# Another table of planned times for the operations of a three-layer decoder kernel

## What was changed

No operation is added or taken away. `PERIOD`, `TIMES`, `SHIFTS` (for items 0, 1, 2, 15, 16, 31, 32, 46, 47), `PIECE_TIMES` (loading and splitting of later weights) and `BIAS_TIMES` (`bo`, the product of the value bias with the output weights on TensorE, and `bor`, its addition on VectorE) get other numbers; banks and buffers are assigned anew from them. The core of the diff, with the first layer's table and the shifts of the first three items:

```diff
-PERIOD = [16.58, 18.31, 28.89]
+PERIOD = [16.65, 18.91, 28.45]
...
-    {"q": [-39.27], "qe": [-37.98], "qh": [-35.99], "qr": [-29.5], "qm": [-26.35], "ql": [-24.01], "qs": [-39.72,
-     -37.97, -36.09], "k": [-40.09], "ke": [-39.54], "kh": [-38.6], "kr": [-36.83], "km": [-26.91], "kl":
-     [-26.08], "ks": [-42.64, -37.29, -36.71], "v": [-17.82], "s1": [-20.14, -20.07, -14.75, -13.23, -12.61,
-     -10.8, -9.36, -7.79], "max": [-16.52, -16.19, -14.42, -10.05, -9.85, -8.63, -7.08, -6.7], "nm": [-5.97],
-     "maxt": [-4.17], "mt": [-4.84], "ml": [-16.39], "s2": [0.99, 1.53, 2.5, 3.12, 4.08, 5.78, 6.36, 7.84],
-     "exp": [2.37, 2.41, 3.13, 3.47, 4.85, 7.52, 8.58, 8.78], "pv": [7.15, 12.5], "za": [9.45, 13.08], "zT":
-     [12.28, 15.61], "z": [14.14, 17.3], "in": [-77.97], "xr": [-26.0], "xh": [-44.9], "xl": [-42.0], "res":
-     [-0.91], "zt": [18.55], "zh": [19.09], "zl": [20.94], "out": [21.46], "sum": [25.73], "rs": [30.72], "norm":
-     [32.01], "causal": [3.67, 3.86, 4.72, 4.78, 8.02, 11.27, 11.6, 12.09], "va": [-17.17]},
+    {"q": [-39.5], "qe": [-36.65], "qh": [-35.05], "qr": [-30.39], "qm": [-27.24], "ql": [-26.79], "qs": [-38.33,
+     -37.33, -36.39], "k": [-40.3], "ke": [-39.83], "kh": [-37.9], "kr": [-36.62], "km": [-28.89], "kl":
+     [-26.77], "ks": [-41.38, -38.22, -36.49], "v": [-18.37], "s1": [-19.01, -18.85, -16.17, -14.89, -14.28,
+     -12.56, -11.54, -9.79], "max": [-18.49, -17.34, -15.94, -13.41, -12.86, -10.49, -10.28, -10.17], "nm":
+     [-8.9], "maxt": [-4.6], "mt": [-4.17], "ml": [-12.39], "s2": [-0.54, -0.47, 1.4, 2.22, 3.01, 4.72, 7.05,
+     7.09], "exp": [1.29, 1.74, 3.09, 3.51, 7.42, 7.74, 9.02, 9.04], "pv": [6.14, 13.71], "za": [8.44, 14.64],
+     "zT": [12.62, 15.53], "z": [13.83, 16.38], "in": [-79.26], "xr": [-22.8], "xh": [-45.5], "xl": [-44.2],
+     "res": [0.75], "zt": [17.78], "zh": [19.11], "zl": [19.42], "out": [20.26], "sum": [27.01], "rs": [30.9],
+     "norm": [33.1], "causal": [3.14, 4.3, 5.5, 6.05, 7.5, 7.59, 9.11, 10.11], "va": [-16.07]},
...
-    0: {"causal": -0.03, "exp": -0.46, "in": -0.01, "k": -1.32, "ke": -6.69, "kh": 0.48, "kl": 2.99, "km": 1.61, "kr": -4.64, "ks": 0.04, "max": -1.38, "maxt": -1.24, "ml": 1.46, "nm": 1.89, "norm": -0.31, "out": 0.55, "pv": 0.26, "q": -0.33, "qe": 3.87, "qh": 3.06, "ql": 0.08, "qm": 0.02, "qr": -0.5, "qs": -1.34, "res": -0.07, "rs": -0.02, "s1": -0.72, "s2": 0.47, "sum": -0.24, "v": -8.39, "va": 1.57, "xh": 3.32, "xl": 2.72, "xr": -0.96, "z": -0.07, "zT": -1.68, "zh": 0.53, "zl": -0.06, "zt": 1.22},
-    1: {"causal": -0.38, "exp": 0.63, "in": 3.98, "ke": 0.4, "kl": 0.58, "km": 0.61, "kr": 9.06, "ks": -1.35, "max": -0.31, "maxt": -1.81, "ml": 0.15, "mt": 0.26, "nm": -0.17, "norm": 0.13, "out": 0.15, "pv": 0.08, "q": 0.15, "qe": -0.02, "qh": 1.76, "ql": 1.5, "qm": -0.95, "qr": 3.84, "qs": 0.98, "res": 1.34, "rs": -1.2, "s1": -0.67, "s2": 0.7, "sum": -0.93, "v": -0.26, "xh": -1.56, "xr": 0.6, "z": -0.25, "zT": -0.12, "za": 0.03, "zh": -0.79, "zl": -0.37, "zt": -0.11},
-    2: {"exp": -0.7, "in": 0.58, "k": -9.27, "ke": -1.51, "kh": -1.55, "kl": 2.34, "km": -11.72, "kr": 0.83, "ks": 0.35, "max": 0.31, "maxt": -0.23, "ml": -0.29, "mt": -0.1, "nm": 2.11, "norm": -0.61, "pv": 0.32, "q": -0.15, "qe": 0.81, "qh": 0.73, "ql": 0.29, "qm": -0.29, "qr": -0.52, "qs": 2.16, "res": 1.18, "rs": 0.91, "s1": 0.2, "s2": 0.24, "sum": 0.21, "v": -0.13, "va": 10.42, "xl": -9.11, "xr": 0.04, "za": 0.57, "zh": 0.07, "zl": -0.2, "zt": 0.39},
+    0: {"causal": 1.01, "exp": -0.55, "in": 3.2, "k": -0.04, "ke": 1.22, "kh": 0.04, "kl": -0.2, "km": 0.62, "kr": -3.16, "ks": 1.64, "ml": -0.02, "mt": 0.48, "nm": -0.28, "norm": -0.04, "out": 2.69, "pv": 1.59, "qe": -1.09, "qh": 0.87, "ql": 9.5, "qm": -0.79, "qr": 1.08, "qs": 0.66, "res": -0.07, "s1": 3.97, "s2": 1.63, "sum": -0.2, "v": -1.44, "va": 0.3, "xh": -0.69, "xl": -0.04, "xr": 1.07, "z": 0.22, "zT": 2.59, "za": 0.94, "zh": 0.5, "zt": 1.81},
+    1: {"causal": 0.43, "exp": 0.18, "in": -3.98, "k": -3.56, "ke": -0.42, "kl": -2.1, "km": 0.58, "kr": 3.84, "ks": -6.32, "max": -0.56, "maxt": -0.36, "ml": -3.76, "mt": 1.14, "nm": -0.72, "norm": 0.06, "pv": 0.54, "q": 3.43, "qe": -1.23, "qh": -0.19, "ql": -0.61, "qm": 0.15, "qr": 0.09, "qs": -6.67, "res": 0.65, "rs": 0.32, "s1": 1.95, "s2": 2.4, "sum": 0.66, "v": -2.75, "va": 0.84, "xh": 0.4, "xl": 1.52, "xr": -3.28, "z": 0.68, "zT": 0.33, "zh": -0.94, "zl": -1.83, "zt": -0.15},
+    2: {"causal": 0.39, "exp": -0.52, "in": 1.8, "k": -8.41, "ke": 2.19, "kh": 0.74, "kl": 1.91, "km": -3.76, "kr": 2.26, "ks": 2.68, "max": 0.26, "maxt": 0.15, "ml": -2.05, "mt": 0.47, "nm": 1.46, "norm": -0.1, "out": 0.17, "q": 0.55, "qe": 1.72, "qh": 1.45, "ql": 1.86, "qm": -2.53, "qr": -3.35, "qs": -0.06, "rs": 0.81, "s1": 2.44, "sum": 1.32, "v": 2.21, "va": -0.93, "xh": -12.35, "xl": -9.54, "z": 0.68, "zT": -0.27, "za": 0.18, "zh": 0.13, "zl": -1.74},
...
-BIAS_TIMES = [(-36.51, -3.51), (134.24, 143.56)]
+BIAS_TIMES = [(-27.38, -57.89), (133.26, 140.23)]
```

More of the change, by code:

```diff
@@ L60 @@
 RB_COLS = 2 * D + E
-PERIOD = [16.58, 18.31, 28.89]
+PERIOD = [16.65, 18.91, 28.45]
 TIMES = [
[21 rows of a table removed]
[L88 to L95, removed]
[8 rows of a table added]
+     "norm": [33.1], "causal": [3.14, 4.3, 5.5, 6.05, 7.5, 7.59, 9.11, 10.11], "va": [-16.07]},
[12 rows of a table added]
+     -23.67, -19.94, -18.8, -15.5, -15.16, -10.78, -9.61], "max": [-23.51, -22.57, -19.37, -17.73, -14.15,
[3 rows of a table added]
+     [-57.01], "xl": [-54.92], "gexp": [-27.59], "gtop": [-20.22], "gateT": [-18.57], "cbt": [-17.56], "bias":
+     [-10.15], "eb": [-8.19], "expert": [-7.18, -6.96, -2.93, 1.62, 4.99, 9.63, 10.59, 16.61], "combine": [-4.99,
+     -3.31, -0.01, 5.74, 7.07, 13.0, 13.47, 20.05], "zadd": [30.71, 32.62], "stat": [43.49], "rs": [54.69],
+     "norm": [53.16], "store": [110.95]},
 ]
 SHIFTS = {
[9 rows of a table removed]
[9 rows of a table added]
 }
 PIECES = ["qk1", "vo1", "qk2", "vg2", "e0", "e1", "e2", "e3"]
-PIECE_TIMES = [(2.66, 41.04, 44.25), (42.91, 75.59, 78.22), (83.74, 108.08, 112.42), (113.82, 132.86, 144.04), (141.3, 174.57, 179.3), (169.82, 207.21, 211.26), (260.47, 275.88, 300.34), (313.27, 332.29, 336.11)]
-BIAS_TIMES = [(-36.51, -3.51), (134.24, 143.56)]
+PIECE_TIMES = [(-8.49, 40.1, 47.02), (43.97, 76.14, 80.28), (71.5, 90.0, 111.17), (112.45, 133.83, 143.74), (140.64, 174.8, 178.0), (177.55, 192.88, 213.63), (266.43, 287.47, 303.57), (323.0, 337.9, 343.55)]
+BIAS_TIMES = [(-27.38, -57.89), (133.26, 140.23)]
 def starts():
```

## The computation

```python
x = _layernorm(x + attn(x))                  # qkv, 16 heads of 16, causal softmax, projection
x = _layernorm(x + xattn(x, ctx, ctx, mask)) # q from x, k and v from ctx, masked softmax, projection
x = _layernorm(x + ffn(x))                   # unmasked attention without projection
                                             # + top-2 of 8 experts, each x @ W[e] + b[e]
```

## Where the time went without the edit

| | before |
|---|---|
| device time, median of 3 | 900.43 us (898.69 to 901.26) |
| profiled execution | 899.34 us |
| its span | 897.5 us |
| TensorE (PE) busy | 868.2 us, 97% |
| VectorE (DVE) busy | 751.5 us, 84% |
| ScalarE (ACT) busy | 587.0 us, 65% |
| GpSimd (POOL) busy | 417.1 us, 46% |
| mean granted TensorE clock | 0.993 of full speed |

### Profiler output for the unedited kernel

The page is one execution under the profiler, slowest core; times in us unless marked ns, Lnnn a source line. Parts: engine busy times, 40 slices in busy tenths (PEclk is TensorE's granted clock), DMA queues, the critical chain, the costliest instruction groups (busy, mean ns, idle before and its releaser), DMA issues.

```text
span 897.5 us, 28533 instructions
## 1 busy us (share of the span) xinstructions
PE 868.2 (97%) x10018; PEld 747.9 (83%) x10018; DVE 751.5 (84%) x3509; ACT 587.0 (65%) x1211; POOL 417.1 (46%) x588
## 2 busy tenths in 40 slices
PE   7899999999999999999999999999999999999996
PEld 4688888888888898989888888888888888888874
DVE  3679887888888989888887888888888888888895
ACT  3678888788878878787878754454444444554533
POOL 7588888888874545454444321212222222222201
PEclk9899999999999999999999999999999999999998
DMA  5666566555544555444443221233333333333111
GB/s 176 166 178 174 147 175 167 151 164 153 146 121 126 138 129 138 115 131 121 125 115 102 68 75 54 65 84 84 84 84 84 84 85 84 84 84 83 47 51 37
DMA packets 98269, 100.58 MB, mean 112 GB/s; under 512 B 10705, under 2 KB 90705, under 8 KB 98129
## 3 DMA queue, kind: packets, MB, share of 16 engines
q1 hardware_dynamic: 98128, 98.77, 40.0%
HBM read 18.25 MB, written 4.19 MB: 25 GB/s over the span
## 4 chain that ended last, share of the span: by engine, by line
PE 86%; issue 7%; ACT 2%; POOL 2%; DVE 1%; DMA 1%; SPq 1%; ACTq 0%; POOLq 0%; DVEq 0%
PE work L512 45%; PE work L655 10%; PE max_scores L609 9%; PE scores L632 9%; PE work L664 4%; PE scores L635 3%; PE work L673 2%; PE work L537 2%; ACT attn L815 1%; PE work L518 1%; SPq L439 1%; PE work L620 1%; DMA q_stack<-neg_max_t 1%; PE max_scores L612 0%; DVE max_scores L982 0%
## 5 line engine op out<-in xcount | busy, mean ns | idle before, releaser
L815 ACT ACTIVATE attn<-scores 128x512 f32<-128x512 f32 x384 | 218.3, 597 | 112.2 <-PE scores L632 87.4
L982 DVE CUSTOM_DVE_ANT_0 max_scores<-max_scores,mask_qk 128x128 f32<-128x128 f32 x872 | 223.1, 324 | 28.8 <-PE max_scores L609 27.9
L1098 POOL TENSOR_TENSOR k_full<-k_full,k_parts 128x512 f32<-128x512 f32 x48 | 57.5, 1198 | 241.7 <-ACT k_parts L773 241.6
L609 PE MATMUL max_scores<-k_stack,q_stack 126*128 126x128 bf16 x1536 | 139.2, 221 | 10.7 <-DMA k_stack<-k_parts 5.7
L632 PE MATMUL scores<-q_stack,k_stack 128*128 128x128 bf16 x1536 | 138.7, 220 | 1.7 <-DMA q_stack<-neg_max_t 0.5
L1057 DVE SCALAR_TENSOR_TENSOR x_all<-work,combine,x_all 128x256 f32<-128x256 f32 x256 | 122.8, 481 | 10.2 <-PE work L512 5.3
L985 DVE TENSOR_REDUCE neg_max<-max_scores 128x4 f32<-128x512 f32 x166 | 110.5, 682 | 23.4 <-PE max_scores L609 20.1
L609 PEld LDWEIGHTS max_scores<-k_stack,q_stack 126*128 126x128 bf16 x1536 | 98.7, 98 | 36.9 <-issue 19.9
L982 DVE DVE_READ_ACCUMULATOR2_ANT neg_max<- 128x1 f32 x872 | 123.2, 141 | 0.0
L512 PE MATMUL work<-split_hi,w_hi 128*128 128x256 f32 x384 | 117.2, 305 | 0.9 <-DVE split_lo L884 0.8
L632 PEld LDWEIGHTS scores<-q_stack,k_stack 128*128 128x128 bf16 x1536 | 95.0, 98 | 25.8 <-issue 12.9
(11 more groups left out here) (126 smaller groups left out, 2030.1 us busy)
## 6 DMA issues: line engine op xcount, KB each, us to landing
k_stack<-k_parts SPq DMA_DIRECT2D x288, 128.0 KB, 2.5
q_stack<-q_parts SPq DMA_DIRECT2D x288, 128.0 KB, 2.5
in_t<-in_xt SPq DMA_DIRECT2D x16, 256.0 KB, 3.2
x_all<-in_x SPq DMA_DIRECT2D x16, 256.0 KB, 4.0
in_t<-in_ct SPq DMA_DIRECT2D x16, 256.0 KB, 3.4
out<-x_all SPq DMA_DIRECT2D x16, 256.0 KB, 2.4
stage<-in_e SPq DMA_DIRECT2D x4, 512.0 KB, 5.0
stage<-in_qk SPq DMA_DIRECT2D x2, 512.0 KB, 3.3
```

The source lines that it names most:

```text
L609: mm = pe.matmul(dst[:, b, h2, :], head(QS, n, 2 * p + h2, b, ROWS), head(KS, n, 2 * p + h2, b, ROWS), start=(b + h2 == 0), stop=(b + h2 = ...
L815: act.activation(attn("exp", n, p)[:, :, :], SS[g % 2][:, :, :, :].rearrange("k b h q -> k (b h) q"), ACT.Exp).then_inc(probs_done, 1)
L982: ins = dve.tensor_tensor_reduce(scores, scores, MQ[l][:, :], -1.0, HUGE, ALU.add, ALU.min, NM[n % 2][:, b, h:h + 1])
L1098: pool.tensor_tensor(FULL[x][:, :, :], FULL[x][:, :, :], PART[x][:, 0, :, :], ALU.subtract).then_inc(rest_done[x], 1)
```

## Timing with the edit

Change in run time: -1.0%.

| | before | after |
|---|---|---|
| first chip, median of 6 each | 900.30 us | 890.63 us (888.93 to 893.21) |
| ratio, 95% interval | | 0.9899 (0.9878 to 0.9919) |
| second chip | 897.87 us | 892.64 us, ratio 0.9929 (0.9910 to 0.9948) |
| third chip | 900.62 us | 892.30 us, ratio 0.9910 (0.9883 to 0.9937) |
| profiled execution, first chip | 899.34 us, span 897.5 | 893.21 us, span 891.4 |

The gain is real: 9.1 us by the ratio on the first chip, 6.4 and 8.1 us on two others, for 0.3% of 900 us, 2.7 us, as the bound of "no change".

A forecast was written before the change was run, and what follows sets the result against it. TensorE was taken to bound the kernel nearly everywhere, leaving only idle time to gain: 2.5 us first score, 1.5 us keys, 1.5 us clock, summing to 5.5, plus about 0.5 elsewhere. Forecast 894.4 us, range 889.5 to 899.0.

The forecast's parts named there:

- The clearing: Start-up, GpSimd: lowest key part goes ahead of it, stacks land about 3 us sooner, first score at 22.4 instead of 24.9 us.
- The new wait: Start-up: keys of item 1 precede values of item 0, need a split ending at 16.5 us; TensorE idles about 1.8 us.
- the bias sum ahead of the split: Start-up, ahead of the split for item 1's keys: costs little.
- Filling with the keys of item 2: Start-up: these keys now precede the score pieces and fill the gap's rest; 1.5 us of full-speed work already done.
- Half clock: 15 to 30 us, clock 0.82: the smaller gap should spare part of the lower-clock stretch, some 1.5 us.
- The layers and seams: First layer, seams and end: small differences of both signs, about 0.5 us gained.
- the middle has nothing to give: Middle layers: no gain; from 290 to 520 us TensorE idles 0.7 us.
- a new order can't shorten its work: TensorE, whole kernel: reordering can cut only its idle time, mainly in start-up, first layer and behind the last matmuls.
- The way to the other side: First two layers: reader too close behind producer, 0.3 us in each of 32 items, 9.6 us, about 904 us; slower 0.09.

## Afterwards

### Why the prediction was right, and where its steps were off

The forecast was 894.4 us, 6.0 us under before, in a range from 889.5 to 899.0. The kernel took 890.6 us, 9.1 us less by the ratio; 6.4 and 8.1 us less on two other chips. Direction and range held, for reasons that are partly others than those named.

**Main cause.** No single cause carries the gain. The largest part that an experiment isolates is the place of GpSimd's clearing of the third stacks, behind item 0's lowest key part instead of ahead of it. Moved alone in the old kernel it gave 2.2 us (ratio 0.9976, 0.9963 to 0.9989), part of it by less time at half clock (3.4 instead of 6.8 us in its trace). Put back in the changed kernel it left 4.5 us of gain where the changed kernel has 6.4 to 9.1. The rest, from the traces: 1.6 us at the seam of the first two layers, 1.1 us in the third layer, 0.2 us at the end in the profiled execution and 1.1 us or more in four of seven traces of the new order, less half-clock time in most executions by their mean clocks, and 0.8 us lost between items 17 and 33.

**The clearing.** Forecast: the stacks land 3 us sooner, and with the wait for item 1's split the first score piece starts at 22.4 instead of 24.9 us. The order was read rightly, the start was not: it came at 25.4 us. The lead showed behind it, as the keys of item 2 were already done and the eight score pieces then ran on; at the values of item 0 it was 2.7 us. Only 1.4 us of that is the new table's: the rest came with a full clock 1.9 us earlier in the warm-up, which a kernel with the old order up to item 14 had as well, with its values of item 0 at 41.3 us.

**The new wait, sized too small.** Forecast 1.8 us ahead of the keys of item 1; the traces have 3.2, 3.0 and 4.7 us. The forecast took both ends from the old trace. In the profiled execution TensorE was free 0.9 us earlier, by the sooner full clock in its warm-up, and the split of item 1 on VectorE ended at 17.0 instead of 16.5 us. VectorE's operations are slower beside GpSimd's subtractions: a cast of 128x256 took 1.09 instead of 0.29 us, a two-input operation 1.26 instead of 0.42. That comes with the early start and not with the new order: with the old order up to item 14 and the first three-pass matmul at 9.0 us two such operations took 1.26 and 1.28 us, yet the split took 0.68 us and ended at 15.9. What the new order adds is the bias sum ahead of the split, 0.41 us, which the forecast held to cost little, and a split that then falls beside GpSimd's subtraction for the lowest key part, 1.29 us. The Trainium skill, GPSIMD Engine Reference, section Specifications, says that GpSimd's memory interfaces are shared with VectorE and that instructions with two inputs in that memory contend. By that page the two-input operation should suffer, and the trace agrees (1.26 for 0.42 us).

**Filling with the keys of item 2.** Forecast 1.5 us. In the old kernel, moving these keys along with the clearing gave 2.1 us, no more than the clearing alone: they waited 3.51 us for their split, which ScalarE made at 21.9 us. In the new table they don't wait, as the split moved to 15.8 us. The forecast credited the move of the matmuls and did not name the move of the split without which they wait. What the keys are worth in the new table was not measured alone.

**Half clock, sized too small in the median, wrong in the profiled pair.** Forecast 1.5 us saved. The profiled execution of after saved none: 6.8 us at half clock, as before, only earlier. But of six executions on that chip three had a mean clock of 0.997 and spans of 887.1 to 888.5 us, against 891.4 us at 0.993, so 3 to 4 us less. 0.004 of 890 us is 3.6 us of full-speed time, about what 6.8 us at half clock cost (3.4). On the third chip the mean clock went from 0.991 (median) to 0.9945, 3.1 us by the same reckoning. That the spared half clock explains why the median gained 3 us more than the profiled pair is drawn from these clocks and spans and is not shown: no trace of a 0.997 execution was taken, on the second chip four executions at one clock, 0.995, differ by 3.7 us in span, and part of the 3 us can be the late score piece of the last items, whose wait of 0.75 to 1.04 us the profiled execution has and four of seven traces of the new order have not. The Trainium skill, TensorE: Matmul & The Clock Gate, section "What's actually happening", has two speeds of the array, 1.2 and 2.4 GHz; the clock records here show only 0.5 and 1.0 of full speed.

**The layers and seams.** Forecast 0.5 us in all, and that the middle has nothing to give, as TensorE doesn't idle there. The seam of the first two layers gave 1.6 us: between the values of items 14 and 17 TensorE's idle time fell from 2.2 to 1.0 us, the wait of 1.24 us for the maxima to 0.20 and one of 0.36 us for a stack to nothing. The forecast had looked at busy time in long windows, not at single waits. And "a new order can't shorten its work" was the step that failed outright: in the third layer TensorE has no idle time in either kernel, yet the item takes 23.69 instead of 23.80 us. That this pace follows the table is shown, since a kernel with the old table in that layer keeps 23.80 and two with the new one have 23.69. What accounts for the size is how kinds of matmul alternate. Where a float32 matmul of 256 columns or more follows a bf16 one of 128, 0.055 us are lost, and ten items have 70 such places before and 50 after: 20 of them are 1.1 us, and 1.07 us were gained. In the second layer the number went the other way, from 9 to 20 in ten items, 0.6 us, and the pace from 15.37 to 15.44 us per item (items 19 to 29), 0.7 us. No run changed the number of these places alone, so this is an account from the rows and not an experiment.

**The way to the other side** (0.3 us of new waiting in each item of two layers) did not come, but its mechanism exists: three kernels that mixed the tables took 905.7 to 909.2 us, with waits of 1.5 to 3.9 us at the joints and twice the time at half clock or more.

### What to carry to other kernels

A fixed order is read for what it puts ahead of the last producer of a wait: here 3.5 us of memsets that nobody needed yet stood ahead of a 1.2 us subtraction that the busiest engine waited for. Moving a consumer forward pays only if its producers on the other engines move too, and a gain in the start-up shrinks downstream into the next stack or maximum, so read the lead at a later mark, not at the first wait that vanished. Before a lead in one pair of traces is credited to the change, see whether the clock became full at the same time in both: here that alone moved the first three-pass matmul by up to 1.6 us between executions. Halves of two tuned orders don't add up; to find a share, change one number in a whole table, and read the pace of a stretch far from the edit.

### What the runs showed of the hardware

Besides VectorE's slower operations beside GpSimd's (1.09 for 0.29 us and 1.26 for 0.42), one thing was not expected: a change from a short bf16 matmul to a wide float32 one costs TensorE about 0.055 us, and the engine counts as busy in it. TensorE's timeline of before, in the third layer, four score matmuls and then three-pass ones:

```profile
575.08 0.40 PE L609 MATMUL max_scores<-k_stack,q_stack 126*128 126x128 bf16 x4
575.28 0.36 PE L512 MATMUL work<-split_hi,w_hi 128*128 128x256 f32 x1
575.49 0.28 PE L512 MATMUL work<-split_lo,w_hi 128*128 128x256 f32 x1
575.60 0.28 PE L512 MATMUL work<-split_hi,w_lo 128*128 128x256 f32 x1
```

Score matmuls start 0.056 us apart and three-pass ones 0.12. The first three-pass matmul is recorded as starting 0.03 us behind the last score matmul, and the second starts 0.20 us behind the first. That makes 0.23 us where 0.056 + 0.12 = 0.18 would do. Behind a long matmul nothing is lost, as in the timeline of after:

```profile
30.44 0.38 PE L612 MATMUL max_scores<-mask_qk,ident_b 128*128 128x512 bf16 x1
30.47 0.47 PE L512 MATMUL work<-split_hi,w_hi 128*128 128x256 f32 x1
30.78 0.28 PE L512 MATMUL work<-split_lo,w_hi 128*128 128x256 f32 x1
30.89 0.28 PE L512 MATMUL work<-split_hi,w_lo 128*128 128x256 f32 x1
```

Here the second three-pass matmul starts 0.31 us behind the first, but 0.22 us of the stretch are the own time of the 512-column matmul ahead of them (another such one, at 25.64 us, is followed by the next matmul at 25.86), and 0.34 us from its start are 0.22 + 0.12. Loading the weights of a three-pass matmul takes 0.19 us in the records and those of a score matmul 0.10; that the longer load does not fit behind a matmul of 0.056 us would explain both cases, but this is a reading, not an experiment. So a page with 99% busy still hides time that depends on how kinds of matmuls are interleaved.
